# Projection chunks of the next stage between the heads of this one, with a rotation two heads ahead

**Profile.** One profiled execution on the slowest core, in us unless ns is written; L12 is line 12 of the kernel. 1 busy time (PEld: TensorE's weight loads), 2 busy tenths in 40 slices (PEclk: granted clock), 3 DMA queues, 4 the chain that ended last, 5 costly groups with the idle time before them and its releaser, 6 DMA issues.

```text
span 8173.5 us, 64323 instructions; the slowest of 8 cores (8117.4 to 8173.5 us)
## 1 busy us (share of the span) xinstructions
PE 5268.7 (64%) x23362; PEld 2286.3 (28%) x23362; DVE 2048.7 (25%) x3223; ACT 1112.2 (14%) x1322; POOL 561.5 (7%) x1064
## 2 busy tenths in 40 slices
PE   1226116143161155998989898881998989898981
PEld 0002002011020022443434343330443434343430
DVE  3431652634616600001010202114001010202024
ACT  1112313313312211100001010100100001010100
POOL 0000000000000000010110101010010110101010
PEclk9999557566575577999999999995999999999885
DMA  3226014032060076443434343442443434343332
GB/s 81 77 81 115 0 21 83 0 61 43 0 96 8 5 139 127 73 71 68 70 67 72 66 71 62 70 80 98 74 72 67 72 65 72 67 70 63 62 62 103
DMA packets 420674, 542.42 MB, mean 66 GB/s; under 512 B 251920, under 2 KB 268560, under 8 KB 412176
## 3 DMA queue, kind: packets, MB, share of 16 engines
q0 software_dynamic: 152640, 403.85, 29.5%
q1 hardware_dynamic: 267728, 134.46, 6.3%
HBM read 891.61 MB, written 50.33 MB: 115 GB/s over the span
## 4 chain that ended last, share of the span: by engine, by line
PE 60%; DVE 21%; DMA 6%; issue 5%; ACT 5%; SPq 2%; DVEq 1%; ACTq 0%; POOLq 0%
PE pb L881 25%; PE pb L786 25%; PE pb L342 5%; DVE invn_b L433 4%; DVE mids L843 3%; PE pb L605 2%; DVE attn_st L538 2%; ACT L463 2%; DMA x_tm<-x 1%; DMA x_tm<-xs 1%; SPq L554 1%; ACT fk L474 1%; DMA wup_b<-wup 1%; SPq L578 1%; DVE ot_b L971 1%
## 5 line engine op out<-in xcount | busy, mean ns | idle before, releaser
L881 PE MATMUL pb<-mids,wdn_b 128*128 128x512 bf16 x9216 | 2035.1, 385 | 109.0 <-DVE mids L843 109.0
L786 PE MATMUL pb<-xn_tb,wup_b 128*128 128x512 bf16 x9216 | 2050.0, 386 | 73.4 <-DMA wup_b<-wup 72.0
L881 PEld LDWEIGHTS pb<-mids,wdn_b 128*128 128x128 bf16 x9216 | 911.2, 99 | 1233.1 <-issue 207.2
L786 PEld LDWEIGHTS pb<-xn_tb,wup_b 128*128 128x128 bf16 x9216 | 912.2, 99 | 1210.5 <-issue 221.5
L843 DVE TENSOR_TENSOR mids<-mids,pb 128x4096 bf16<-128x4096 bf16 x64 | 282.9, 4421 | 2130.7 <-ACT mids L803 2125.3
L903 DVE TENSOR_TENSOR acc_tb<-acc_tb,pb 128x512 f32<-128x512 f32 x320 | 220.0, 688 | 1494.4 <-PE pb L881 1494.4
L803 ACT ACTIVATE mids<-pb 128x512 bf16<-128x512 f32 x576 | 344.0, 597 | 1630.6 <-PE pb L786 1627.4
L342 PE MATMUL pb<-xn_st,wbuf 128*128 128x512 bf16 x2048 | 457.3, 385 | 156.2 <-DMA xn_st<-xn_scr 139.5
L401 PE MATMUL pb<-un_b,rt_sb 128*64 128x512 bf16 x96 | 58.1, 605 | 696.0 <-DVE un_b L435 696.0
L257 PE MATMUL pb<-id_sb,xn_tm 128*128 128x128 bf16 x512 | 130.6, 268 | 517.0 <-DVE xn_tm L223 443.4
L861 POOL DMA_DIRECT2D wdn_b<-wdn x576 | 305.5, 544 | 1969.9 <-PE pb L881 1587.8
(11 more groups left out here) (93 smaller groups left out, 2411.2 us busy)
## 6 DMA issues: line engine op xcount, KB each, us to landing
wup_b<-wup POOLq DMA_DIRECT2D x288, 512.0 KB, 5.1
wdn_b<-wdn POOLq DMA_DIRECT2D x576, 256.0 KB, 5.5
wbuf<-wq POOLq DMA_DIRECT2D x64, 512.0 KB, 6.0
wbuf<-wo POOLq DMA_DIRECT2D x64, 512.0 KB, 6.2
x_tm<-x SPq DMA_DIRECT2D x16, 1024.0 KB, 6.4
x_tm<-xs SPq DMA_DIRECT2D x16, 1024.0 KB, 6.3
wbuf<-wk POOLq DMA_DIRECT2D x32, 512.0 KB, 6.1
wbuf<-wv POOLq DMA_DIRECT2D x32, 512.0 KB, 5.8
```

The lines of the kernel that those rows point to most:

```text
L786: ins = t.matmul(pb[k % 2][:, 0:CH], wup_b[i % 2][:, kc * 128:(kc + 1) * 128], xn_tb[:, kc * TB + n * CH:kc * TB + (n + 1) * CH], start=(k ...
L881: ins = t.matmul(pb[4 + idx % 2][:, 0:CH], wdn_b[(mc * EG + e3) % 6][:, dc * 128:(dc + 1) * 128], mids[:, e3 * DCN * TB + dc * TB + n * CH ...
```

**Timings so far.**

| | us |
|---|---|
| measured, lowest of 2 runs | 8144.02 |
| the profiled execution's own time | 8174.52 |
| its span, slowest core | 8173.5 |
| the first stage's start to the fourth stage's end in it | 651 to 2870 |
| output projection | 2870 to 3212 |
| experts and the end | 3212 to 8174 |

**Computes.**

```python
xn = layernorm(x)
q, k, v = xn @ Wq.T + bq, xn @ Wk.T + bk, xn @ Wv.T + bv     # 16, 8 and 8 heads of 128
q, k = rope(q), rope(k)                                      # x*cos + rotate_half(x)*sin
feat(x): p = (x / max(|x|, 1e-6)) @ R.T;  [sin(p), cos(p)] / sqrt(128)
out = feat(q) . (feat(k) x v)                                # per token, across heads
s = out @ Wo.T + bo
g = silu(ffn(xn))                # 2 shared and 16 routed experts, top 2, computed densely
x = x + s * g
```

**Change tried.** The q, k and v buffers get a second copy. The projection of the first stage stays alone; that of stage st+1 is emitted within stage st, one chunk after each head's feature matmuls (24 chunks), the last 8 after the loop. The rotation matmul runs two heads ahead, and ScalarE copies its result from PSUM to a bf16 buffer `pq_sb` with Copy; VectorE multiplies that copy with the sines. To make room, `invn_b` shares `nsq_b`, `parg_b` shares `rrA`, and the output projection's input has one buffer for two; the constant `ones1` is set later.

```diff
+    pq_sb = [sb2(f"pq_sb{i}", [128, ST], BF16) for i in range(2)]
-    invn_b = [sb2(f"invn_b{i}", [128, ST], F32) for i in range(2)]
+    invn_b = nsq_b
-    parg_b = [sb2(f"parg_b{i}", [128, ST], F32) for i in range(2)]
+    parg_b = rrA
-    woin_b = [sb2(f"woin_b{i}", [128, 16 * 512], BF16) for i in range(2)]
+    woin_b = [sb2("woin_b0", [128, 16 * 512], BF16)] * 2
...
+        t_ops = []
+        for hh in range(NHEADS + 2):
+            if hh >= 2:
+                k = hh - 2
+                t_ops.append(("nsq", k))
+                t_ops.append(("phi", k))
+                if nxt:
+                    t_ops.append(("qkv", k))
+            if hh < NHEADS:
+                t_ops.append(("pq", hh))
+        if nxt:
+            for j in range(NHEADS, NOC):
+                t_ops.append(("qkv", j))
...
+        s_ops = []
+        for hh in range(NHEADS + 2):
+            if hh >= 2:
+                k = hh - 2
+                s_ops.append(("sqrt", k))
+                s_ops.append(("sin", k))
+                if nxt:
+                    s_ops.append(("evq", k))
+            if hh < NHEADS:
+                s_ops.append(("pqe", hh))
+        if nxt:
+            for j in range(NHEADS, NOC):
+                s_ops.append(("evq", j))
...
+                    inc(s.activation(out=pq_sb[k % 2][:],
+                                     in_=pb[4 + k % 2][:, 0:ST],
+                                     func=AF.Copy, bias=0.0, scale=1.0), "cS")
...
-                inc(v.tensor_mul(sb_[:], pb[4 + hh % 2][:, 0:ST], s_), "cV")
+                inc(v.tensor_mul(sb_[:], pq_sb[hh % 2][:], s_), "cV")
...
-            if tc2 >= 2:
-                wt(y, "Y", "mT", caps[f"wo{tc2 - 2}"])
+            if tc2 >= 1:
+                wt(y, "Y", "mT", caps[f"wo{tc2 - 1}"])
```

More of the change, by code:

```diff
@@ L110, in build_program @@
     ones128 = sbuf("ones128", [128, 128], BF16)
-    ones1 = sbuf("ones1", [1, 128], BF16)
     eps_sb = sbuf("eps_sb", [128, 1], F32)
@@ L168, in _ @@
         inc(v.memset(ones128[:], 1.0), "cV")
-        wt(v, "V", "cV", cnt["cV"])
-        inc(v.memset(ones1[:], 1.0), "cV")
         wt(v, "V", "cV", cnt["cV"])
@@ L269, in build_program @@
     wbuf = [sb2(f"wbuf{i}", [128, 2048], BF16) for i in range(3)]
-    q_f = sb2("q_f", [128, H * ST], BF16)
-    k_f = sb2("k_f", [128, HKV * ST], BF16)
-    v_gf = sb2("v_gf", [128, HKV * ST], BF16)
+    q_f = [sb2(f"q_f{i}", [128, H * ST], BF16) for i in range(2)]
+    k_f = [sb2(f"k_f{i}", [128, HKV * ST], BF16) for i in range(2)]
+    v_gf = [sb2(f"v_gf{i}", [128, HKV * ST], BF16) for i in range(2)]
+    pq_sb = [sb2(f"pq_sb{i}", [128, ST], BF16) for i in range(2)]
     fq = sb2("fq", [128, STG * 256], BF16)
@@ L304, in build_program @@
     caps = {}
-    for st in range(NST):
[L307 to L338, removed]
-                else:
[L340 to L404, removed]
@@ new lines, in build_program, with ev_at, qkvT_at @@
+    NV = 10
+    cv16 = lambda g: 1 if g == 0 else 3 * g
+    camk = lambda g: 2 if g == 0 else 3 * g + 1
+    cev = lambda q: (3 * q + 5) if q <= STG - 2 else 3 * STG
+    def ev_at(st, j):
+        if st == 0:
+            return caps["ev0"] + j + 1
+        C = caps[st - 1]
+        return C["S0"] + C["Spos"][("evq", j)]
+    def qkvT_at(st, j):
+        if st == 0:
+            return caps["qkv0"] + j + 1
+        C = caps[st - 1]
+        return C["T0"] + C["Tpos"][("qkv", j)]
+    @blk.sync
@@ new lines, in _ @@
+    def _(y):
+        ap = bass.AP(xn_dram.tensor, 0, [[KCN * TC, 128], [TC, KCN], [1, ST]])
+        inc(y.dma_start(out=xn_st[0][:], in_=ap), "dn0", 16)
+    xn_ld0 = ("dn0", cnt["dn0"])
+    caps["qkv0"] = cnt["mT"]
+    caps["ev0"] = cnt["cS"]
+    wld0 = []
+    @blk.gpsimd
+    def _(g):
+        for j in range(NOC):
+            if j >= 3:
+                wt(g, "G", "mT", qkvT_at(0, j - 3))
+            sname = f"dw{j % 3}"
+            inc(g.dma_start(out=wbuf[j % 3][:],
+                            in_=qkvsrc[j][0][qkvsrc[j][1]]), sname, 16)
+            wld0.append((sname, cnt[sname]))
@@ new lines, in _ @@
+    @blk.tensor
+    def _(t):
+        wt(t, "T", *xn_ld0)
+        for j in range(NOC):
+            wt(t, "T", *wld0[j])
+            if j >= 2:
+                wt(t, "T", "cS", ev_at(0, j - 2))
+            else:
+                wt(t, "T", "cS", caps["ev0"])
+            for kc in range(KCN):
+                ins = t.matmul(pb[j % 2][:, 0:ST],
+                               wbuf[j % 3][:, kc * 128:(kc + 1) * 128],
+                               xn_st[0][:, kc * ST:(kc + 1) * ST],
+                               start=(kc == 0), stop=(kc == KCN - 1))
+            inc(ins, "mT")
@@ new lines, in emit_qkv_evac @@
+    def emit_qkv_evac(s, st, j):
+        if j < 16:
+            dst = q_f[st % 2][:, j * ST:(j + 1) * ST]
+            bias = bq_sb[:, j:j + 1]
+        elif j < 24:
+            hk = j - 16
+            dst = k_f[st % 2][:, hk * ST:(hk + 1) * ST]
+            bias = bk_sb[:, hk:hk + 1]
+        else:
+            hk = j - 24
+            dst = bass.AP(v_gf[st % 2], hk,
+                          [[HKV * ST, 128], [128, STG], [8, 16]])
+            bias = bv_sb[:, hk:hk + 1]
+        inc(s.activation(out=dst, in_=pb[j % 2][:, 0:ST], func=AF.Identity,
+                         bias=bias, scale=1.0), "cS")
@@ new lines, in _ @@
+    @blk.scalar
+    def _(s):
+        for j in range(NOC):
+            wt(s, "S", "mT", qkvT_at(0, j))
+            wt(s, "S", "cS", cnt["cS"])
+            emit_qkv_evac(s, 0, j)
+    for st in range(NST):
+        nxt = st + 1 < NST
+        C = caps.setdefault(st, {})
+        C["T0"] = T0 = cnt["mT"]
+        C["S0"] = S0 = cnt["cS"]
+        C["G0"] = G0 = cnt["cV"]
+        t_ops = []
[11 more added lines that the diff above has]
+                t_ops.append(("qkv", j))
+        Tpos = {op: i + 1 for i, op in enumerate(t_ops)}
+        C["Tpos"] = Tpos
+        co_mT0 = T0 + len(t_ops)
+        s_ops = []
[11 more added lines that the diff above has]
+                s_ops.append(("evq", j))
+        Spos = {op: i + 1 for i, op in enumerate(s_ops)}
+        C["Spos"] = Spos
+        gl_at = lambda hh, k: G0 + NV * hh + k
+        C["glue_cV_end"] = G0 + NV * NHEADS
+        coV0 = G0 + NV * NHEADS
+        if nxt:
+            @blk.sync
+            def _(y, st=st):
+                if st + 1 >= 2:
+                    wt(y, "Y", "mT", qkvT_at(st - 1, NOC - 1))
+                ap = bass.AP(xn_dram.tensor, (st + 1) * ST,
+                             [[KCN * TC, 128], [TC, KCN], [1, ST]])
+                inc(y.dma_start(out=xn_st[(st + 1) % 2][:], in_=ap),
+                    f"dn{(st + 1) % 2}", 16)
+            C["xn_ld"] = (f"dn{(st + 1) % 2}", cnt[f"dn{(st + 1) % 2}"])
+            wldn = []
+            C["wld"] = wldn
+            @blk.gpsimd
+            def _(g, st=st):
+                for j in range(NOC):
+                    if j >= 3:
+                        wt(g, "G", "mT", qkvT_at(st + 1, j - 3))
+                    else:
+                        wt(g, "G", "mT", qkvT_at(st, NOC - 1))
+                    sname = f"dw{j % 3}"
+                    inc(g.dma_start(out=wbuf[j % 3][:],
+                                    in_=qkvsrc[j][0][qkvsrc[j][1]]), sname, 16)
+                    wldn.append((sname, cnt[sname]))
+        @blk.scalar
+        def _(s, st=st, nxt=nxt, T0=T0, S0=S0, Tpos=Tpos, Spos=Spos,
+              gl_at=gl_at, s_ops=s_ops):
+            if st >= 1:
+                wt(s, "S", "mT", caps[st - 1]["core_mT_end"])
+                wt(s, "S", "cV", caps[st - 1]["glue_cV_end"])
+            for op in s_ops:
+                kind, k = op
+                if kind == "pqe":
+                    wt(s, "S", "mT", T0 + Tpos[("pq", k)])
+                    if k >= 2:
+                        wt(s, "S", "cV", gl_at(k - 2, 1))
+                    wt(s, "S", "cS", cnt["cS"])
+                    inc(s.activation(out=pq_sb[k % 2][:],
+                                     in_=pb[4 + k % 2][:, 0:ST],
+                                     func=AF.Copy, bias=0.0, scale=1.0), "cS")
+                elif kind == "sqrt":
+                    wt(s, "S", "mT", T0 + Tpos[("nsq", k)])
+                    if k >= 2:
+                        wt(s, "S", "cV", gl_at(k - 2, 6))
+                    wt(s, "S", "cS", cnt["cS"])
+                    inc(s.activation(out=nsq_b[k % 2][:],
+                                     in_=pb[6 + k % 2][:, 0:ST],
+                                     func=AF.Sqrt), "cS")
+                elif kind == "sin":
+                    wt(s, "S", "cV", gl_at(k, NV))
+                    wt(s, "S", "cS", cnt["cS"])
+                    if k < H:
+                        dst = bass.AP(fq, k * 16,
+                                      [[STG * 256, 128], [256, STG], [1, 16]])
+                    else:
+                        dst = bass.AP(fk, k - H,
+                                      [[STG * 128, 128], [128, STG], [8, 16]])
```

(115 more changed lines are left out.)

**Forecast.** It took the serial head loop, with VectorE waiting for ScalarE's root, and the projection before it as the path. -288 + 260 + 25 + 32 gave about +30 us: 8200 us against 8174.5, range 8050 to 8320.

**After the run.** New time over old: 0.9732, so faster.

The changed kernel takes 0.9732 of the time before, with a 95% interval of 0.9717 to 0.9746: some 218 us less on a mean of 8137 us. The traced execution took 7912.92 us, its span 7911.6 us. Only executions in which neither half of the chip ran longer at a lower granted clock are compared, and in the experiments few of these were left, so the intervals there are wide.

The account below looks back on a forecast made before the run.

Parts of the forecast that it names:

- a later square root in every head: In the head loop, ScalarE's root comes 4.0 us later at the low clock, about 1.8 us at the high one.
- third table load: On ScalarE in each head, switching from sine to Identity and again to square root adds a load of 1.28 us.
- The cost inside the loop: Later roots in the head loops: 72 heads cost 130 to 288 us, entered in the sum as 260 us.
- the low clock: Granted clock 0.50, expected mostly in the head loop; a chunk takes some 6.8 us there, against 3.55 us at 0.95.
- What leaves the path: Three of four projections before the head loops shrink to 8 chunks, about 32 us: 96 us each, 288 us in all.
- filling the lookahead: At each stage's start, filling the two-head lookahead costs about 8 us, 32 us in all.
- the copy and its load: In the last stage, without chunks, the rotation copy and its table load cost some 25 us.
- the single input buffer: In the output projection, one input buffer costs nothing, as the queue already loads one at a time.

**Why the prediction was wrong.**

It forecast +30 us, no change, and the kernel became 218 us faster (ratio 0.9732, 0.9717 to 0.9746). The mechanism was right in part: chunks leave the projection stretch, and come back, for less, as a later square root in every head. But a third table load in each head, which the prediction counted in that return, does not exist, and a wait at the stage borders, which is half of the gain, is not in its sum. Both errors lie against the change.

**Main cause of the outcome.** The gain of 221.5 us up to the output projection has two halves. With all 32 chunks kept together behind the head loop, but ahead of the attention stores, the three stage periods are 112 us shorter than before; with 24 of them put into the loop, 117 us more go, and the first start and the last stage give back 8. The first half is TensorE's wait at three stage borders, 36.4, 37.7 and 39.2 us, for an input load queued behind 16 stores. The second is 24 chunks a stage that take some 85 us on their own (24/32 of 113.8 us of matmuls) and lengthen the loop by 31 us within it: 310.3 us without, 341.7 us with them. Of the 163 us that this makes in three stages, a later input wait in two of them takes back 47.

**The cost inside the loop: 260 us forecast, 94 us measured.** This is the step that failed worst. It said that the root of each head comes 4.0 us later at the low clock and 1.8 at the high one, mostly the low one. (The terms named beside the 4.0 us, a chunk of 6.8 less 4.4 that VectorE covers, 0.69 for the eviction, 0.6 for the copy and 1.28 for a third table load, come to 5.0; what takes off the last 1 us is not said.)

- The third table load, 92 us over 72 heads, does not exist. The prediction took the loads in front of the first Identity and of the first root after it for a sign that Identity has a table of its own. The changed kernel has 96 loads for the sine and 96 for the root (92 at the root, 4 at the first copy of a stage), and none between sine and eviction. With Gelu as the eviction's function 72 loads appear and the loops grow by 98 us: so much this term was worth. In the kernel before, the loads that were misread stand at the first activations of separately emitted parts of ScalarE's program; why they were placed there no run settles. The Trainium skill, "ScalarE: Activation LUTs", section "Table sets: the hidden batching unit", says that cheap functions, copy and identity among them, are in every set; the trace agrees, with no load at 72 evictions behind a sine. By the Trainium skill, "ScalarE: Activation LUTs", section "What ACT_TABLE_LOAD costs", a switch takes about 2.66 us with a drain. Here 72 more switches lengthen the three stage periods by 101 us, 1.40 us each, and the measurement decides.
- The clock does not stay low. The loop with chunks is granted 0.70 on average, against 0.50 before, the lower of the two levels: a chunk is a run of 16 matmuls without a pause where the loop had single ones, and within many chunks the clock goes over to the higher level. In a chunk of 5.39 us the weight loads first come 0.43 us apart, and the last six in 1.18 us. A chunk takes 4.7 to 6.6 us, not 6.8. With half of its matmuls left out the loops shorten by 48 us in all, which is what the chunks overhang ScalarE's own order: about 1 us in each of 48 q heads and nothing in 24 k heads, where 2.4 us in each of 72 were forecast. The other half of the 94 us, 46, is left with half chunks too (325.6 against 310.3 us a loop), and is about the eviction, 0.69 us on 72 heads.

**What leaves the path: 288 us forecast, about 368 measured** (112 at the borders, and three times 85 us of chunks). The prediction read the projection's stretch from 1214 us on, and took the time before it for the core part. But the core part ended at 1190.6 us, and 24 us of pure issuing of stores lay between; 10 us more of the wait for the input lie within the 128 us that it counted as chunks. With the load alone put ahead of the stores, the kernel before gains 68 us in its periods: the input waits of 113 us go, but 38 us come back as waits for weights, which then load beside the stores. So the changed order matters twice: the work behind the border no longer needs the load, and the projection no longer meets the stores.

**Smaller terms.** The start of a stage was to cost 8 us for filling the lookahead, 32 in all; it costs about 24 us in two stages, 47, and for another reason: the first chunk waits 23.4 us for the same late load. The last stage was to lose 25 us to the copy and its load; its loop takes 309.9 us against 308.7. That the single input buffer of the output projection costs nothing fits: its waits for that input are 131.5 us, before 130.3.

**What to carry to other kernels.**

Work put into a serial loop costs what it adds to the engine that the loop waits for, not its length on the idle engine: here 1.3 us a head for a chunk that takes 3.55 us among others and 4.7 to 6.6 us in the loop. Before a border between two stages is counted as work, look at the queue that issues the transfers: a load behind 16 stores kept TensorE waiting 36 to 39 us, which the busy times of a stretch hide and its idle times show. An activation table load is to be counted for each pair of neighbouring functions, and from a trace in which these two really follow each other in one stretch of the program.

**What the runs showed of the hardware that had not been expected.**

Silu behind a sine needs no table load (none in 72 evictions), Gelu needs one each time (72 loads of 1.28 us). Issuing 16 scattered stores occupied SyncE's queue for 23.7 to 25.7 us, and for 72 to 75 us where the projection's weight loads ran beside them. The granted clock rose from 0.50 to 0.70 in a loop in which TensorE is busy 146 of 342 us, in bursts of 4.7 to 6.6 us with gaps of about 8 us.
